# Reordering the arithmetic of a tridiagonal reduction step: unnormalised reflector, column products on VectorE

### Which function is being tuned?

```python
h = relu(layernorm(x))
degv = A.sum(0) + A.sum(1) - diagonal(A)
Ln = dinv[:, None] * (diag(degv) - A) * dinv[None, :]
_, U = eigh(Ln)                               # all eigenvectors of a 120 x 120 matrix
agg = einsum('vn,bvd->bnd', U, h)
out = relu(agg @ W1 + b1) @ W2 + b2
# non-local attention block on out (1x1 convolutions, maxpool, softmax), batch norm
z = w_y + out
return x + einsum('nv,bvd->bnd', U, z) + z
```

### What does the change do?

The step works on the reflector before it is divided by its norm: `rf = x - SG * e` is formed on VectorE and one TensorE product gives its dots with y and with the next column (`dv`, `cv`), which replaces the dots of y with x and the unit vector and a separate dot of the column. The correction of `y` by the last step's rank-two update is summed first (`ca`, `cb`, `cc`) and subtracted from `A x` in one operation, where two fused operations followed `A x` before. The products of the update's column are formed on VectorE (`mq`, `YC[.., 1]`) from the row vector in PSUM in place of the last column of the outer product, and GpSimd loses four small operations of each step (`cols`, `xms`, `gam`, `gr`), of which VectorE takes over three in other forms. ScalarE does the p outer product ahead of the root, TensorE makes the rows by transposes instead of products with the identity, and `SCHEDULE` puts the leaf operations into other slots. The declarations of buffers and semaphores, and two waits for `s_xy` ahead of the places that read `xy`, are left out here.

```diff
-SCHEDULE = (("Lk X2", "S", "rS", "A1", "Ln dp", "", "", "c", "cL c2", "Lmax e2", "t3 rE", "dlt"),
-            ("", "", "", "", "den", "", "", "rden", "ns", "o", "nf f o2", "thr X1 rc2"))
+SCHEDULE = (("Lk X2", "", "S", "rS A1", "Ln dp", "", "c", "cL c2", "Lmax e2", "t3 rE", "dlt", ""),
+            ("", "", "", "", "den", "rden", "ns", "o", "o2", "nf f", "rc2", "thr X1"))
...
-            y1, xy, r11 = bank[4][:, 0:STEPS], bank[4][:, 128:128 + STEPS], bank[5][:, 0:STEPS]
+            RX = bank[6], bank[1]
+            dv, cv, xy = bank[4][:, 0:STEPS], bank[4][:, 128:128 + STEPS], bank[5][:, 0:STEPS]
 
             def x_(k, n):
-                return F[0:n, 3 * k + 3:3 * k + 4]
+                return F[0:n, 4 * k + 4:4 * k + 5]
+
+            def p_(k, n):
+                return F[0:n, 4 * k + 6:4 * k + 7]
...
                 if k == LEAF_AT:
                     leaf_begin()
                 leaf_part(k, 0)
+                leaf_part(k, 1)
+                if k > 0:
+
+                    dve.wait_ge(s_mq, k)
+                    dve.wait_ge(s_colp, k)
+                    TT(YC[0:m, k, 1:2], colp[0:m, c], mq[0:m, k - 1:k], ALU.subtract).then_inc(s_col, 1)
+                leaf_part(k, 2)
 
                 dve.wait_ge(s_sq, k + 1)
-                ch.mark(TS(sgh[0:m, c], DX[0:m, 2:3], 0.0, 0.5, ALU.is_lt, ALU.subtract))
+                ch.mark(TS(sgh[0:m, c], DX[0:m, 3:4], 0.0, 0.5, ALU.is_lt, ALU.subtract))
                 if k > 0:
-
+                    ch.mark(TT(ca[0:m, c], x_(k - 1, m), DX[0:m, 2:3], ALU.mult))
+                ch.wait(back=1 if k > 0 else 0)
+                STT(out=SG[0:m, c], in0=sq[0:m, c], scalar=1e-9, in1=sgh[0:m, c], op0=ALU.max,
+                    op1=ALU.mult).then_inc(s_sg, 1)
+                if k > 0:
                     dve.wait_ge(s_qg, k)
+                    ch.mark(TT(cb[0:m, c], qg[0:m, k - 1:k], DX[0:m, 0:1], ALU.mult))
+
+                dve.wait_ge(s_sg, k + 1)
+                ch.mark(TT(es[0:m, c], F[0:m, 4 * k + 3:4 * k + 4], SG[0:m, c], ALU.mult))
+                if k > 0:
+                    ch.wait(back=1)
+                    ch.mark(TT(cc[0:m, c], ca[0:m, c], cb[0:m, c], ALU.add))
+                ch.wait(back=1 if k > 0 else 0)
+                TT(F[0:m, 4 * k + 5:4 * k + 6], x_(k, m), es[0:m, c], ALU.subtract).then_inc(s_rf, 1)
 
                 dve.wait_ge(s_ax, k + 1)
                 if k > 0:
-                    ch.mark(STT(out=av[0:m, c], in0=x_(k - 1, m), scalar=DX[0:m, 1:2], in1=AX_[0:m, 0:1],
-                                op0=ALU.mult, op1=ALU.subtract, reverse1=True))
-                    ch.wait(back=1)
+                    ch.wait()
+                    TT(YC[0:m, k, 0:1], AX_[0:m, 0:1], cc[0:m, c], ALU.subtract).then_inc(s_y, 1)
                 else:
-                    ch.wait()
-                ch.mark(STT(out=SG[0:m, c], in0=sq[0:m, c], scalar=1e-9, in1=sgh[0:m, c], op0=ALU.max, op1=ALU.mult))
-                leaf_part(k, 1)
+                    dve.tensor_copy(YC[0:m, k, 0:1], AX_[0:m, 0:1]).then_inc(s_y, 1)
+                dve.reciprocal(SB[0:m, c], SG[0:m, c]).then_inc(s_sb, 1)
                 if k > 0:
-                    ch.wait(back=1)
-                    STT(out=yv[0:m, c], in0=qg[0:m, k - 1:k], scalar=DX[0:m, 0:1], in1=av[0:m, c],
-                        op0=ALU.mult, op1=ALU.subtract, reverse1=True).then_inc(s_y, 1)
-                else:
-                    dve.tensor_copy(yv[0:m, c], AX_[0:m, 0:1]).then_inc(s_y, 1)
+                    dve.wait_ge(s_col, k)
+                ch.mark(TT(cS[0:n, c], YC[0:n, k, 1:2], SG[0:n, c], ALU.mult))
+                ch.mark(TT(nv[0:m, c], SG[0:m, c], DX[0:m, 3:4], ALU.subtract))
+                leaf_part(k, 3)
                 ch.wait()
-                ch.mark(TT(v1[0:m, c], DX[0:m, 2:3], SG[0:m, c], ALU.subtract))
-                dve.reciprocal(SB[0:m, c], SG[0:m, c]).then_inc(s_sb, 1)
-                leaf_part(k, 2)
-                ch.wait()
-                dve.reciprocal(rv[0:m, c], v1[0:m, c]).then_inc(s_rv, 1)
-                leaf_part(k, 3)
-
+                ch.mark(dve.reciprocal(rn[0:m, c], nv[0:m, c]))
+                leaf_part(k, 4)
                 dve.wait_ge(s_sb, k + 1)
                 dve.wait_ge(s_y, k + 1)
-                ch.mark(TT(um[0:m, c], yv[0:m, c], SB[0:m, c], ALU.mult))
-                dve.wait_ge(s_rv, k + 1)
-                leaf_part(k, 4)
-
-                if k > 0:
-                    dve.wait_ge(s_col, k)
+                ch.mark(TT(um[0:m, c], YC[0:m, k, 0:1], SB[0:m, c], ALU.mult))
+                ch.wait(back=1)
+                TT(gv[0:m, c], SB[0:m, c], rn[0:m, c], ALU.mult).then_inc(s_gv, 1)
+                leaf_part(k, 5)
                 ch.wait()
-                ch.mark(TT(dm[0:n, c], cols[0:n, c] if k > 0 else A1[0:n, n:n + 1], um[0:n, c], ALU.subtract))
-                leaf_part(k, 5)
+                ch.mark(TT(pd[0:n, c], YC[0:n, k, 0:1], cS[0:n, c], ALU.subtract))
+                leaf_part(k, 6)
+                dve.wait_ge(s_gv, k + 1)
+
+                dve.wait_ge(s_xsb, k + 1)
+                ch.mark(TT(xms[0:n, c], xsb[0:n, c], gv[0:n, c], ALU.mult))
+                ch.wait(back=1)
+                TT(p_(k, n), pd[0:n, c], gv[0:n, c], ALU.mult).then_inc(s_pg, 1)
+                ch.mark(TT(gg[0:m, c], gv[0:m, c], gv[0:m, c], ALU.mult))
+                leaf_part(k, 7)
+                ch.wait(back=1)
 
                 dve.wait_ge(s_dy, k + 1)
-                ch.mark(STT(out=nw[0:m, c], in0=SB[0:m, c], scalar=xy[0:m, c], in1=y1[0:m, c],
-                            op0=ALU.mult, op1=ALU.subtract))
-                ch.wait(back=1)
-                TT(F[0:n, 3 * k + 4:3 * k + 5], dm[0:n, c], rv[0:n, c], ALU.mult).then_inc(s_pg, 1)
-                leaf_part(k, 6)
-                ch.wait()
-
-                dve.wait_ge(s_xms, k + 1)
-                STT(out=x_(k + 1, n), in0=xms[0:n, c], scalar=nw[0:n, c], in1=um[0:n, c],
-                    op0=ALU.mult, op1=ALU.add).then_inc(s_x, 1)
-                leaf_part(k, 7)
-
-                dve.wait_ge(s_rr, k + 1)
-                ch.mark(STT(out=q1[0:m, c], in0=SG[0:m, c], scalar=r11[0:m, c], in1=y1[0:m, c],
-                            op0=ALU.mult, op1=ALU.subtract))
+                STT(out=x_(k + 1, n), in0=xms[0:n, c], scalar=dv[0:n, c], in1=um[0:n, c],
+                    op0=ALU.mult, op1=ALU.subtract, reverse1=True).then_inc(s_x, 1)
+                ch.mark(STT(out=t2[0:m, c], in0=SG[0:m, c], scalar=cv[0:m, c], in1=dv[0:m, c],
+                            op0=ALU.mult, op1=ALU.subtract, reverse1=True))
                 leaf_part(k, 8)
                 ch.wait()
-                ch.mark(TT(q2[0:m, c], q1[0:m, c], nw[0:m, c], ALU.add))
+
+                ch.mark(TT(k2[0:m, c], t2[0:m, c], gg[0:m, c], ALU.mult))
                 leaf_part(k, 9)
                 ch.wait()
 
-                dve.wait_ge(s_gr, 2 * k + 2)
-                ch.mark(STT(out=k2[0:m, c], in0=q2[0:m, c], scalar=-1.0, in1=gr[0:m, c], op0=ALU.mult, op1=ALU.mult))
+                dve.wait_ge(s_pg, k + 1)
+                STT(out=qg[0:n, c], in0=x_(k, n), scalar=k2[0:n, c], in1=p_(k, n),
+                    op0=ALU.mult, op1=ALU.subtract, reverse1=True).then_inc(s_qg, 1)
                 leaf_part(k, 10)
-                ch.wait()
-
-                dve.wait_ge(s_pg, k + 1)
-                STT(out=qg[0:n, c], in0=x_(k, n), scalar=k2[0:n, c], in1=F[0:n, 3 * k + 4:3 * k + 5],
-                    op0=ALU.mult, op1=ALU.add).then_inc(s_qg, 1)
+                if k + 1 < STEPS:
+                    dve.wait_ge(s_qg, k + 1)
+                    TT(mq[0:n, c], qg[0:n, c], RX[k % 2][0:n, n - 1:n], ALU.mult).then_inc(s_mq, 1)
                 leaf_part(k, 11)
...
 
             def x_term(k):
 
                 n = N - 2 - k
-                act.wait_ge(s_qg, k + 1)
+                if k + 1 < STEPS:
+                    act.wait_ge(s_mq, k + 1)
+                else:
+                    act.wait_ge(s_qg, k + 1)
                 act.wait_ge(s_xrow, k + 1)
                 act.activation(RXS[0:n, k % 2, 0:n], RX[k % 2][0:n, 0:n], ACT.Copy,
                                scale=qg[0:n, k:k + 1]).then_inc(s_rx, 1)
...
-                act.wait_ge(s_dx, k + 1)
-                act.activation(sq[0:N - 1 - k, k:k + 1], bank[3][0:N - 1 - k, 3:4], ACT.Sqrt,
-                               scale=4.0).then_inc(s_sq, 1)
+                m = N - 1 - k
+                c = slice(k, k + 1)
                 s, half_ = divmod(k - LEAF_AT, 2)
                 turned = 0 <= s < SWEEPS and half_ == 1
                 if k >= 1:
                     p_term(k - 1)
+                act.wait_ge(s_dx, k + 1)
+                act.activation(sq[0:m, c], bank[3][0:m, 4:5], ACT.Sqrt, scale=4.0).then_inc(s_sq, 1)
...
-            def x_factor(k):
+            def x_over_norm(k):
 
                 m, c = N - 1 - k, slice(k, k + 1)
                 pool.wait_ge(s_sb, k + 1)
```

(96 more changed lines are left out.)

### What did one profiled run look like?

How to read it: one execution, slowest core, us unless ns; L and a number is a source line. 1 busy time by engine, 2 the same in 40 slices (tenths; PEclk the granted TensorE clock), 3 DMA queues, 4 the chain that set the end, 5 groups by cost and what they waited for, 6 DMA issues and landing times.

```text
span 764.3 us, 14224 instructions; the slowest of 8 cores (761.7 to 764.3 us)
## 1 busy us (share of the span) xinstructions
PE 393.8 (52%) x2444; PEld 314.7 (41%) x2444; DVE 693.3 (91%) x4984; ACT 246.2 (32%) x965; POOL 280.2 (37%) x1166
## 2 busy tenths in 40 slices
PE   4882047776655544333225316620000179999996
PEld 3772046665544433222113215410000058877873
DVE  6788999999999999999998999999999848888883
ACT  1220023333333343334332219920000034454552
POOL 2551035655555555555552003320000014434432
PEclk9999999999999999999999999975555569999999
DMA  4000000000000000000000003300000001122111
GB/s 87 1 2 0 0 2 1 2 2 1 3 2 0 3 1 3 2 1 3 2 1 2 13 0 91 105 1 0 0 0 0 0 1 52 53 56 75 52 53 52
DMA packets 9406, 13.88 MB, mean 18 GB/s; under 512 B 2666, under 2 KB 3298, under 8 KB 9315
## 3 DMA queue, kind: packets, MB, share of 16 engines
q1 hardware_dynamic: 9315, 12.97, 6.3%
HBM read 9.03 MB, written 3.93 MB: 17 GB/s over the span
## 4 chain that ended last, share of the span: by engine, by line
DVE 51%; issue 22%; PE 20%; ACT 3%; DMA 2%; POOL 1%; DVEq 0%; POOLq 0%; ACTq 0%; SPq 0%
PE bank L1913 9%; DVE yv L873 3%; DVE F L906 2%; DVE dm L894 2%; DMA xin<-in_x_dram 2%; DVE av L864 2%; DVE F L901 2%; DVE sgh L857 2%; PE bank L1978 2%; DVE q L911 2%; DVE nw L898 2%; DVE lf L695 2%; DVE k L920 1%; DVE rv L882 1%; DVE qg L925 1%
## 5 line engine op out<-in xcount | busy, mean ns | idle before, releaser
L1405 ACT ACTIVATE sq<-bank 119x1 f32<-119x1 f32 (+58 forms) x118 | 19.5, 166 | 269.2 <-PE bank L1780 269.2
L1788 PE MATMUL bank<-F,yv 119*119 119x2 f32 (+58 forms) x236 | 42.8, 250 | 107.0 <-DVE yv L873 106.9
L1788 PEld LDWEIGHTS bank<-F,yv 119*119 119x119 f32 (+58 forms) x236 | 32.5, 192 | 128.2 <-DVE yv L873 128.1
L1760 PE MATMUL bank<-C,F 118*118 118x118 f32 (+58 forms) x236 | 53.5, 322 | 44.7 <-DVE F L901 44.5
L1699 POOL TENSOR_TENSOR outL<-outA,outH 121x512 fp32r<-121x512 f32 x16 | 20.7, 1291 | 135.4 <-DVE outH L424 135.4
L1599 POOL TENSOR_TENSOR colp<-LQ,RPS 118x1 f32<-118x1 f32 (+58 forms) x117 | 21.8, 187 | 110.5 <-ACT RPS L1367 110.5
L1760 PEld LDWEIGHTS bank<-C,F 118*118 118x118 f32 (+58 forms) x236 | 32.2, 191 | 54.8 <-DVE F L901 54.7
L1685 POOL TENSOR_TENSOR prn<-pr,rsum 128x512 f32<-128x512 f32 x32 | 33.2, 1057 | 55.9 <-DVE rsum L1315 55.9
L1768 PE MATMUL bank<-C,F 118*118 118x118 f32 (+58 forms) x236 | 51.4, 313 | 0.0
L1878 PE MATMUL bank<-C,ev 120*120 120x120 f32 x1 | 0.5, 456 | 86.2 <-DVE bi L971 86.2
L1784 PE MATMUL bank<-F,LQ 119*119 119x1 f32 (+58 forms) x236 | 40.5, 240 | 0.0
(11 more groups left out here) (552 smaller groups left out, 1824.2 us busy)
## 6 DMA issues: line engine op xcount, KB each, us to landing
xin<-in_x_dram SPq DMA_DIRECT2D x16, 240.0 KB, 2.9
xres<-in_x_dram SPq DMA_DIRECT2D x16, 240.0 KB, 3.0
out_dram<-res SPq DMA_DIRECT2D x16, 240.0 KB, 2.7
w_sb<-in_L_gnn_W_dram SPq DMA_DIRECT2D x2, 256.0 KB
C<-consts_dram SPq DMA_DIRECT2D x1, 326.0 KB, 4.3
gwb<-in_L_gnn_g_w_dram SPq DMA_DIRECT2D x1, 60.0 KB
thb<-in_L_gnn_th_w_dram SPq DMA_DIRECT2D x1, 60.0 KB
phb<-in_L_gnn_ph_w_dram SPq DMA_DIRECT2D x1, 60.0 KB
```

The lines of the kernel that those rows point to most:

```text
L1760: mm(bank[0][0:n, 0:n], spread(F[0:n, 3 * k + 4:3 * k + 5], n), ident[0:n, 0:n], start=True, stop=True).then_inc(s_row, 1)
L1788: mm(bank[4][0:m, k:k + 129:128], spread(yv[0:m, k:k + 1], m), F[0:m, 3 * k + 2:3 * k + 4], start=True, stop=True).then_inc(s_dy, 1)
```

### What were the times without the change?

| what | us |
|---|---|
| time, median of 3 runs | 766.52 (766.24 to 767.02) |
| span of the profiled execution, slowest core | 764.3 |
| spans of the 8 cores in it | 761.7 to 764.3 |
| VectorE (DVE) busy | 693.3 (91%) |
| TensorE (PE) busy | 393.8 (52%) |
| GpSimd (POOL) busy | 280.2 (37%) |
| ScalarE (ACT) busy | 246.2 (32%) |

### What was expected?

VectorE's operations in order were taken to bound the 118 steps: 0.38 us more issue each, 45 us, less up to 18 us absorbed in second steps. About 33 us was taken, giving 799 us, range 776 to 819.

### Did it help?

Change in run time: +9.4%.

| what | before | after |
|---|---|---|
| time, median of 4 executions | 766.58 us | 838.87 us (838.46 to 839.22) |
| ratio, 95% interval | | 1.0941 (1.0926 to 1.0957) |
| span of the profiled execution, slowest core | 764.3 us | 837.0 us (its own time 839.1) |
| VectorE instructions in the program | 4984 | 5925 |
| GpSimd busy | 280.2 us | 204.6 us |

A forecast was written before the change was run, and what follows sets the result against it.

The forecast's parts named there:

- VectorE's order sets the pace of the steps: In the 118 steps, the number of operations VectorE passes through in order counts; it is busy 268.78 of 273 us.
- engines relieved elsewhere give nothing: Four operations off GpSimd, the earlier sum for y and cheaper TensorE rows save nothing, as VectorE does not wait there.
- the change makes the kernel slower: Whole kernel: 799 us predicted, about 33 us added, with chance 0.85 of slower, 0.03 the same, 0.12 faster.
- each step costs 0.38 us of added issue, 45 us at most: VectorE issue per step rises from about 1.48 to 1.86 us, costing 45 us over 118 steps if nothing is absorbed.
- The sum: Over 118 steps, 45 us of issue less up to 18 us absorbed leaves 27 to 45 us, taken as about 33.
- the longer chains of dependent operations of the steps without sweeps: Steps without sweeps, 2.21 us each, get longer dependent chains and so gain nothing; no added time was given for the chains.
- the second steps of a sweep's pair absorb what is added: Waits in the 48 second steps could take up all their 0.38 us, saving 18 us and leaving 27 us.

### Why was the prediction wrong?

The prediction was 799 us, between 776 and 819; the kernel took 838.87 us. The main cause of the 72.3 us: the new step gives VectorE, which takes its operations in program order, eight more operations a step and new dependent links between them, on which it waits; the prediction had a price for the operations and none for the waits. The operations add about 0.35 us of issue a step (24 operations, 3 of them fused, against 16, 6 of them fused: 3 x 0.13 + 21 x 0.067 = 1.80 against 6 x 0.13 + 10 x 0.067 = 1.45), 41 us over 118 steps if none of it is absorbed. With eight independent plain operations put into each step of the kernel before, and nothing else changed, the time rose 48.3 us, 0.41 us a step for 0.54 us of issue (8 x 0.067); at that rate the 0.35 us make 0.35 / 0.54 x 48.3 = 31 us, an estimate. So the number of operations accounts for 31 to 41 us, and as much, the other 31 to 41 us, has to be something else.

- That VectorE's order sets the pace of the steps, and that engines relieved elsewhere give nothing: right in the main. VectorE is busy 345.00 of 351.08 us in the stretch with sweeps, GpSimd lost 76 us of busy time while the kernel became slower, and the new ScalarE order and the TensorE transposes alone in the kernel before took 763.13 us, 3.3 us off, a gain of the first 15 steps, where VectorE does wait for ScalarE.
- That the change makes the kernel slower: right.
- That each step costs 0.38 us of added issue, 45 us at most: right as the issue of the operations (0.35 us at 0.067 us for a plain and 0.13 us for a fused one), wrong as the most that a step can lose. The sum knew only absorption, between nothing and all of the second steps' share, and had no term for new waits; it named the longer chains of dependent operations of the steps without sweeps and priced them at nothing. That is the step that failed: the steps lost 71.5 us, 0.61 us each on average, where the sum allowed 0.38. The five late steps without sweeps went from 2.27 to 2.78 us on average, 0.52 us, where eight independent operations cost them 0.21 us.
- That the second steps of a sweep's pair absorb what is added (the prediction saved up to 18 us there): right in part for operations that depend on nothing (0.33 us of 0.54 paid, while the first steps, which were full, paid 0.63), wrong for this change, whose second steps lost 0.57 us. The waits in them are of use only to an operation whose operands are there; by the diff, most of the new ones feed each other. The first steps lost 0.72 us, twice the issue.
- The price of a link: two plain operations that do not depend on each other start 0.07 us apart, two that do start 0.17 us or more apart when nothing stands between (`nv` to `rn` 0.17, `mq` to the column 0.17), since the second waits for the end of the first, which the rows show at 0.14 us. The Trainium skill, in "Perfetto Trace Analysis", section "DVE / Act Engine Instruction (TENSOR_ADD, Activation, etc)", says the same of the order of events: a VectorE instruction's semaphore goes out only when its writes are acknowledged, and that is the profiled end, while the next instruction may begin to fetch as soon as the engine has finished executing; the trace agrees, with 0.07 us against 0.17 us.

What shows that waits on links are a part of their own: with `ca`, `cb`, `cc`, y, `es`, the reflector, `cS` and `pd` fused into four operations, whose issue is the same (0.52 us for 0.54), the changed kernel took 826.23 us, 12.6 us less. With the column's two operations given back to GpSimd it took 816.51 us, 22.4 us less, where the two operations are worth 12 us at the measured rate (2 / 8 x 48.3) and 16 us at full issue: the chain `qg`, `mq`, column had put 0.49 us between `qg` and the next step's `sgh`, which were 0.14 us apart before. With both it took 805.33 us. And with two operations taken away, `xms` and `gg` given to GpSimd, it took 836.63 us, only 2.2 us less: `xms` had stood inside a link, and the p behind it still waits for its own operand `pd` (0.19 us apart with `xms` between, 0.25 without; the edit puts a second wait ahead of p, so this is no clean price). So the runs show 19 to 23 us of waits, 12.6 by fusing and 6 to 10 at the column.

What stays open: the kernel with both undone is still 38.9 us slower than before, and all of that lies in the 96 steps with sweeps, 0.38 us in a first and 0.43 us in a second step of a pair; in the others it is level with the kernel before (0.06 us less a step ahead of the sweeps, 0.10 us more behind them). Its 0.20 us more of issue would be 19 us there if all of it is paid. For the rest the remaining links (the scaling through `nv`, `rn` and `gv`) and the new slots of the leaf operations are candidates; that the slots matter is not shown, since they were not tried alone.

### What carries over to other kernels?

On an engine that is full and works in order, price a rewrite by two counts, the operations and the dependent neighbours with nothing between them; a busy share near 100% hides the second, because the first of two linked operations counts as busy for most of the time that the second waits (0.14 of 0.17 us). Splitting a fused operation into two plain ones is even in issue (0.13 against 2 x 0.067 us) and still lost here: undoing four such splits gained 12.6 us, though one independent operation stood between most of the halves. Work taken off an engine that nobody waits for buys nothing, and taking away an operation that fills the distance between two dependent ones brings little (2.2 us here for two in every step).

### What did the runs show of the hardware?

A VectorE operation of one column can take three times its usual time while GpSimd works on the matrix:

```profile
24.21 0.43 POOL L1628 TENSOR_TENSOR LQ<-LQ,RXS 115x115 f32<-115x115 f32 x1
24.22 0.42 DVE L908 TENSOR_TENSOR um<-YC,SB 116x1 f32<-116x1 f32 x1
```

This is the changed kernel's timeline in an early step: `um`, 0.14 us elsewhere, starts 0.01 us behind GpSimd's update and ends with it at 24.64. The Trainium skill, in "SBUF — State Buffer", section "SBUF: two separate sides", says that a VectorE operation with two SBUF inputs and a GpSimd operation that reads SBUF take an exclusive lock, and the later one waits until the other is done; these two rows agree. The kernel before has such rows too. Of the step's own VectorE operations, 100 take over one and a half times the short tenth of their line before and 104 after, 14.6 us and 12.1 us beyond it in all (counted over the rows of the two traces), so this does not explain the loss.

A fused operation whose scalar comes from memory holds the next one back for 0.13 us (`av` to `SG` in the kernel before, 300.99 to 301.12), one with a constant scalar for 0.07 us (`SG` to `cb` in the changed kernel, 474.38 to 474.45), as a plain one does, with columns of one element per partition.
